# Reordering the last token steps of a fused audio tower: the last tile's norm, the routing maxima and the one-hot rows

### What does this kernel compute?

```python
h = layer_norm(einsum(layer_norm(x_patches, g1, b1), W) + b, g2, b2)   # 64 x 23 tokens of 512
h = h + attn(_layernorm(h))      # x + rmsnorm of a state-space layer with one step per token
h = h + ffn(_layernorm(h))       # the routed part below

scores = softmax(xf @ w_cls.T)                       # 64 outputs: 32 experts, 32 "zero" ones
_, topk_idx = top_k(scores + bias, 8)
w = scores[topk_idx]; w = w / (w.sum(-1) + EPS) * 1.5
routed = topk_idx < 32
w_r, w_z = where(routed, w, 0), where(routed, 0, w)
pos = place of the token in its expert's list        # up to CAP = 256 for each expert
gu = einsum(tokens of e, w_gate_up[e]); g, u = split(gu, 2)
y = einsum(silu(g) * u, w_down[e])
out = einsum(w_r, y of the token's experts) * (1 + w_z.sum(-1))
```

### What was edited?

On GpSimd, step 11 computes the root of tile 11's norm h before that of tile 9's norm o. On VectorE, step 11 gets its own order behind the routing total (`last_step`): the statistics, centring and scaling of tile 11 and the statistics of its h run first, then those of tile 9's norm o, and the one-hot preparation of tile 8 comes last. In steps 12 and 13 the maximum of the logits is taken before h2 is added, in step 12 before `norm_o.scale`. In step 14 the ranking of the last tile begins between the two one-hot rows of the tile before it.

```diff
--- before.py
+++ after.py
@@ -586,6 +586,12 @@
                 stand(pool)
                 pool.tensor_scalar(xf[t.slot(2)][0:R, D:ROW], wsel[0:R, 0:E], wfac[0:R, :], SCALE, ALU.mult, ALU.mult).then_inc(wts_ready, 1)
 
+            def rstd_o(t):
+                rstd(t, o_links, var_o_ready, mv_o[:, 1:2], 1e-5, ve_o, rs_o[t.slot(2)], rs_o_ready, mv_o[:, 0:1], nm_o, xf_ready)
+
+            def rstd_h(t):
+                rstd(t, h_links, var_h_ready, mv_h[:, 1:2], 1e-5, ve_h, rs_h, rs_h_ready, mv_h[:, 0:1], nm_h, hx_ready, rs1_h)
+
             def rstd_x(t):
                 rstd(t, x_links, var_x_ready, mv_x[:, 1:2], 1e-6, ve_x, rs_x, rs_x_ready, mv_x[:, 0:1], nm_x, x_normed)
 
@@ -597,8 +603,12 @@
                 rstd(s, t_links, var_t_ready, mv_t[:, 1:2], 1e-6, ve_t, rs_t, rs_t_ready)
                 if has(s + -2):
                     wait(pool, exp_done, (s + -2).n - 1)
-                rstd(s + -2, o_links, var_o_ready, mv_o[:, 1:2], 1e-5, ve_o, rs_o[s.slot(2)], rs_o_ready, mv_o[:, 0:1], nm_o, xf_ready)
-                rstd(s, h_links, var_h_ready, mv_h[:, 1:2], 1e-5, ve_h, rs_h, rs_h_ready, mv_h[:, 0:1], nm_h, hx_ready, rs1_h)
+                if final(s):
+                    rstd_h(s)
+                    rstd_o(s + -2)
+                else:
+                    rstd_o(s + -2)
+                    rstd_h(s)
                 if draining(s):
                     move_numbers(s + -4)
                 if draining(s) and s.off > TILES:
@@ -1176,10 +1186,9 @@
                 route.factor()
                 route.write()
 
-            def place_slots(slots, read=True):
-
-                if read:
-                    slots.read()
+            def place_slots(slots):
+
+                slots.read()
                 slots.high()
                 slots.low()
                 slots.hot_low()
@@ -1195,12 +1204,17 @@
 
             def drain(s, norm_o, route, slots):
 
-                if norm_o:
-                    norm_o.scale()
-                    norm_o.add()
                 if s.off <= TILES + 1:
-                    route.maximum()
-                    route.scale_maximum()
+                    if s.off == TILES:
+                        route.maximum()
+                        norm_o.scale()
+                        route.scale_maximum()
+                        norm_o.add()
+                    else:
+                        norm_o.scale()
+                        route.maximum()
+                        norm_o.add()
+                        route.scale_maximum()
                     norm_o.stats()
                     norm_o.aggregate()
                     rank(route)
@@ -1215,10 +1229,39 @@
                 if s.off == TILES + 2:
                     route.maximum()
                     route.scale_maximum()
-                    place_slots(Slots(s + -4), False)
-                    rank(route)
+                    before_last = Slots(s + -4)
+                    before_last.high()
+                    before_last.low()
+                    before_last.hot_low()
+                    route.invert()
+                    route.bias()
+                    before_last.hot_high()
+                    route.best()
+                    route.strike()
+                    route.choose()
                     route.weights()
                     place_slots(slots)
+
+            def last_step(s, norm_h, norm_o, route, slots):
+
+                norm_h.stats()
+                route.invert_total()
+                norm_h.aggregate()
+                low_xn(s + -1)
+                norm_h.centre()
+                norm_h.scale()
+                route.zero_weight()
+                norm_h.stats_of_h()
+                slots.read()
+                norm_h.aggregate_h()
+                norm_o.stats()
+                route.factor()
+                slots.high()
+                norm_o.aggregate()
+                route.write()
+                slots.low()
+                slots.hot_low()
+                slots.hot_high()
 
             def step(s):
 
@@ -1250,6 +1293,9 @@
                     route.choose()
                     route.weights()
                     route.total()
+                if final(s):
+                    last_step(s, norm_h, norm_o, route, slots)
+                    return
                 if norm_h:
                     norm_h.stats()
                 if route:
```

### Where does the old version spend its time?

One profiled execution on the slowest core, in us unless ns is written; L12 is line 12 of the kernel. 1 busy time (PEld: TensorE's weight loads), 2 busy tenths in 40 slices (PEclk: granted clock), 3 DMA queues, 4 the chain that ended last, 5 costly groups with the idle time before them and its releaser, 6 DMA issues.

```text
span 445.6 us, 7911 instructions
## 1 busy us (share of the span) xinstructions
PE 370.9 (83%) x1837; PEld 291.4 (65%) x1837; DVE 365.4 (82%) x790; ACT 278.7 (63%) x452; POOL 185.0 (42%) x306
## 2 busy tenths in 40 slices
PE   4899889999999998672599999999999999898000
PEld 4687768887777786451477777777777777666000
DVE  3999888999999987787599989998999999886032
ACT  3635446565655654354489988888888899875000
POOL 5312334544445433424826544545554465223200
PEclk9999999999999999885699999999999999999755
DMA  8993876565212110111399999999999999983598
GB/s 274 335 233 98 315 226 206 173 185 170 82 63 72 49 49 33 42 61 40 86 301 322 377 373 339 325 358 343 351 366 379 357 331 362 359 253 50 98 422 342
DMA packets 50009, 102.48 MB, mean 230 GB/s; under 512 B 6731, under 2 KB 7371, under 8 KB 49968
## 3 DMA queue, kind: packets, MB, share of 16 engines
q1 hardware_dynamic: 42496, 90.68, 58.0%
q0 software_dynamic: 6752, 11.15, 12.0%
q10 hardware_dynamic: 720, 0.21, 0.2%
HBM read 88.40 MB, written 19.32 MB: 242 GB/s over the span
## 4 chain that ended last, share of the span: by engine, by line
PE 29%; DVE 11%; issue 6%; DMA 5%; ACT 4%; SPq 1%; ACTq 1%; POOLq 0%; DVEq 0%
PE bank L1724 17%; PE bank L1748 8%; DMA ring<-odd_sums 3%; ACT w_hi L887 3%; PE bank L1708 2%; PE bank L1733 2%; DVE m_all L1434 2%; DVE w_lo L1439 1%; DVE xn L1428 1%; DMA sums<-xt,row_idx 1%; ACT late L899 1%; DVE w_lo L1434 1%; DMA small<-token_rows,slot_row 1%; SPq L500 1%; DVE xnT_lo L1449 1%
## 5 line engine op out<-in xcount | busy, mean ns | idle before, releaser
L1434 DVE TENSOR_TENSOR w_lo<-ring,w_hi 128x1024 fp32r<-128x1024 f32 x38 | 46.3, 1218 | 2.8 <-DMA small<-token_rows,slot_row 2.8
L1439 DVE TENSOR_TENSOR w_lo<-ring,w_hi 128x1024 fp32r<-128x1024 f32 x37 | 45.0, 1216 | 0.0
L1434 DVE TENSOR_TENSOR m_all<-ring,m_all 128x1024 fp32r<-128x1024 f32 x36 | 43.8, 1217 | 0.7 <-ACT m_all L881 0.7
L1724 PE MATMUL bank<-m_all,late 128*128 128x512 f32 x144 | 41.1, 407 | 1.2 <-issue 1.2
L887 ACT CAST w_hi<-ring 128x1024 fp32r<-128x1024 f32 x37 | 38.5, 1040 | 0.0
L881 ACT CAST w_hi<-ring 128x1024 fp32r<-128x1024 f32 x38 | 38.1, 1057 | 0.0
L881 ACT CAST m_all<-ring 128x1024 fp32r<-128x1024 f32 x36 | 36.1, 1057 | 1.4 <-DMA ring<-in_L_ffn_w_gate_up_dram 1.2
L629 POOL DMA_INDIRECT small<-token_rows,slot_row x24 | 29.3, 1222 | 10.7 <-issue 10.7
L1560 PE MATMUL bank<-m_all,late 128*128 128x512 f32 x96 | 27.2, 428 | 5.7 <-ACT late L724 5.7
L1724 PEld LDWEIGHTS bank<-m_all,late 128*128 128x128 f32 x144 | 25.7, 188 | 7.2 <-issue 1.6
L1449 DVE TENSOR_TENSOR xnT_lo<-bank,late 128x256 fp32r<-128x256 f32 x37 | 15.7, 424 | 16.1 <-ACT late L899 15.7
(11 more groups left out here) (268 smaller groups left out, 1042.7 us busy)
## 6 DMA issues: line engine op xcount, KB each, us to landing
ring<-in_L_ffn_w_gate_up_dram SPq DMA_DIRECT2D x37, 1024.0 KB, 9.4
ring<-in_L_ffn_w_down_dram SPq DMA_DIRECT2D x37, 512.0 KB, 11.0
xt<-in_x_dram SPq DMA_DIRECT2D x53, 64.0 KB
sums<-h SPq DMA_DIRECT2D x12, 256.0 KB, 2.2
odd_sums<-h SPq DMA_DIRECT2D x12, 256.0 KB, 3.3
token_rows<-xf SPq DMA_DIRECT2D x11, 272.0 KB, 2.3
ring<-sums SPq DMA_DIRECT2D x4, 736.0 KB, 8.1
ring<-odd_sums SPq DMA_DIRECT2D x4, 736.0 KB, 9.4
```

What stands on the lines that cost most here:

```text
L1434: dve.tensor_tensor(wgu_lo[u][:, half, :], wgu[w][:, half, :], wgu_hi[u][:, half, :], ALU.subtract).then_inc(wgu_lo_ready, 1)
L1439: dve.tensor_tensor(wdn_lo[u], wdn[w], wdn_hi[u], ALU.subtract).then_inc(wdn_lo_ready, 1)
L1724: last = pe.matmul(p_gu[u][:, :], (xeT_lo if part == 1 else xeT)[u][:, k, :], (wgu_lo if part == 2 else wgu_hi)[u][:, k, :], start=(part = ...
```

### What were the times without the change?

| | before |
|---|---|
| time, median of 3 runs | 449.5 us (448.77 to 449.55) |
| profiled execution: time, span | 447.65 us, 445.6 us |
| PE busy | 370.9 us (83%) |
| DVE busy | 365.4 us (82%) |
| ACT busy | 278.7 us (63%) |
| POOL busy | 185.0 us (42%) |
| last tile's norm statistics mv_h, start | 184.28 us |
| last tile's hot_lo, start | 205.56 us |
| first transposes of gathered rows on PE, start | 215.17 us |

### Did it help?

New time over old: 1.0037, so close to no change.

| | before | after |
|---|---|---|
| median of 22 runs | 449.62 us | 450.91 us |
| ratio after / before | | 1.0037, 95% interval 1.002 to 1.0054 |
| profiled execution: time, span | 447.65 us, 445.6 us | 451.44 us, 449.4 us |

The change makes the kernel slower, by about 1.3 us between the medians. The two profiled spans differ by 3.8 us, which is more: 2.54 us of that lies ahead of the statistics st_t of tile 11, up to which both kernels run the same order (st_t starts at 178.93 us before and at 181.47 us after). From here on, times of the relay are therefore counted from st_t of the same execution, written "st_t + x".

The account below looks back on a forecast made before the run. A relay of short dependent steps for the last tiles, near 179 to 206 us, was taken to bound the end: 1.85 us lost less 0.8 given back, near 1.1 us slower, 450.6 us, range 449.5 to 451.7.

Parts of the forecast that it names:

- VectorE resumes 1.6 to 2.1 us late: Token step 11: rs_a of tile 10 moves from 187.20 to about 188.9 us, so VectorE goes on 1.6 to 2.1 us later.
- GpSimd's two roots of 1.75 and 1.35 us: GpSimd, step 11: tile 11's h root runs 183.25 to 185.0 us, then tile 9's o root lasts 1.35 us to 186.4.
- The net: Whole relay: 1.85 us lost in step 11 less 0.8 us given back, near 1.1 us slower, 450.6 us.
- the two examples that the prediction gave of a stretched step: GpSimd root steps before the change, nm_o 0.84 us and ve_h 0.46 us, showing that one-hot comparisons beside them may stretch a step.
- The drain gives back 0.8 us: Steps 12 to 14 on VectorE: filled waits and gaps return 0.4, 0.25 and 0.15 us, 0.8 us in all.
- the maximum of step 12 in the wait: VectorE, step 12: the maximum fills part of the wait for rs_a of tile 10, about 0.4 us with the gap behind it.
- the same in step 13: VectorE, step 13: the same gap is filled by the maximum, giving back 0.25 us.
- a ranking gap in step 14: VectorE, step 14: one gap in the ranking is filled, giving back 0.15 us.
- the shift passes to the end: Behind the relay: table, first gather and expert matmuls start when it ends, so any shift reaches the kernel's end.
- The strongest rival: Step 11: tile 9's xf does not hold tile 11's xn; 1.4 us plus 0.8 gained, 447.5 us; chance of faster 0.13.

### Why was the prediction right?

**The main cause: ScalarE works in order, and its next task was made late.** The change brings the last tile's (tile 11's) norm statistics 1.3 us forward on VectorE and lets GpSimd compute their reciprocal root first. For that, tile 9's statistics and root go to the back, and nm_o of tile 9, the last step of its root, comes 3.36 us later (at 7.81 instead of 4.45 us after the start of tile 11's statistics). ScalarE's program, which the change leaves alone, has xf of tile 9 (needs nm_o) ahead of the square of tile 10 and of xn of tile 11. So xn of tile 11 came 1.81 us later instead of earlier, and VectorE, which needs the root of tile 10's square to go on, resumed 2.00 us later. With xf of tile 9 moved behind those two on ScalarE and all else of the change kept, VectorE resumed only 0.36 us later than before the change. So ScalarE's order makes 1.64 us of the 2.00; the other 0.36 us are GpSimd's, which still computed the root of tile 10's square behind that of tile 9. The kernel took 449.58 us then, against 449.92 us before, measured beside it (ratio 0.9959 to 1.0007); the change took 450.91 us against 449.62 us (1.002 to 1.0054).

**VectorE resumes 1.6 to 2.1 us late: right, 2.00 us.** The step was worked out from GpSimd's two roots of 1.75 and 1.35 us one behind the other. They took 1.68 us (ve_h at 185.88 us to the last step's end at 187.58 us, with the gap behind it 1.77 us) and 1.63 us (ve_o at 187.65 to nm_o's end at 189.28 us): the second was stretched where VectorE made its one-hot rows beside it, as the prediction allowed. The net was reckoned with 1.85 us, 0.15 too little. Of the two examples that the prediction gave of a stretched step, only ve_h (0.46 us) ran beside one-hot rows; nm_o (0.84 us) ran beside the scaling of h.

**Which half of step 11 costs: both.** With GpSimd's order put back and VectorE's kept, VectorE resumed 1.12 us late. So 1.12 us come from tile 9's statistics running late on VectorE, and 0.88 us from the swap on GpSimd behind them; the swap by itself was not run.

**The drain gives back 0.8 us: right with its order alone, 0.59 us inside the change.** The prediction had 0.4 us for the maximum of step 12 in the wait, 0.25 for the same in step 13 and 0.15 for a ranking gap in step 14. With the new order of steps 12 to 14 alone, the list of slots (slot_row), which closes VectorE's part, came 0.81 us earlier (0.41, 0.19 and 0.21 us by step) and the expert stage began 0.68 us earlier; the kernel took 448.56 us, a ratio of 0.9961 (0.9939 to 0.9983) to the kernel before. By time alone that is 1.4 us, more than the relay shows, with an interval of 0.8 to 2.7 us; where the rest comes from stays open.

**The net: near 1.1 us slower, 450.6 us forecast; 450.91 us measured. The gain of step 12 is the term that did not hold.** VectorE resumes 2.00 us late and has 0.41 us back when the ranking of tile 9 begins (exinv of step 12). A wait that the prediction did not name then takes 0.36 us more: the position counts of tile 9 stand behind tile 11's mix (the matmuls of the state-space layer) in TensorE's order, and VectorE needs them just ahead of its one-hot rows. TensorE's timeline before the change, from the transposes of tile 11's xn to these counts:

```profile
187.12 1.11 PE L1521 MATMUL bank<-ident,xn 128*128 128x128 f32 x4 [2.71 <-ACT xn L749]
188.90 3.78 PE L1560 MATMUL bank<-m_all,late 128*128 128x512 f32 x8 [0.68 <-ACT late L724]
192.48 1.26 PE L1560 MATMUL bank<-m_all,xnT_lo 128*128 128x512 f32 x4
193.58 0.19 PE L1580 MATMUL bank<-mask,before 128*128 128x32 bf16 x1
```

After the change:

```profile
191.46 1.11 PE L1567 MATMUL bank<-ident,xn 128*128 128x128 f32 x4 [4.78 <-ACT xn L759]
193.25 3.78 PE L1606 MATMUL bank<-m_all,late 128*128 128x512 f32 x8 [0.68 <-ACT late L734]
196.82 1.41 PE L1606 MATMUL bank<-m_all,xnT_lo 128*128 128x512 f32 x4
198.07 0.19 PE L1626 MATMUL bank<-mask,before 128*128 128x32 bf16 x1
```

VectorE reads the counts, first before and then after the change:

```profile
193.83 0.19 DVE L1145 SCALAR_TENSOR_TENSOR kept<-bank,mask 128x32 f32<-128x32 f32 x1
...
198.32 0.19 DVE L1155 SCALAR_TENSOR_TENSOR kept<-bank,mask 128x32 f32<-128x32 f32 x1 [0.27 <-PE bank L1628]
```

The counts come 1.95 us later, counted from the start of tile 11's statistics (16.60 instead of 14.65 us): 1.81 us from the mix's later start, 0.14 us from its slower end. VectorE reads them 0.25 us behind their start in both, so of step 12's 0.41 us only 0.05 us pass. With the drain's order alone they passed whole, but there the counts came at 14.03 us: TensorE ran the transposes of xn in 0.66 us, at a granted clock of 1.00, where before the change they took 1.11 us at 0.50, with the same order ahead of them. With the counts at 14.65 us, the gain of step 12 would have been near nothing there too (an estimate from these places).

Steps 13 and 14 give back 0.31 and 0.23 us, so the list of slots comes 1.41 us late, where the prediction's terms make 1.05 us. Another 0.18 us are added from there to the gathered rows, a stretch that took 4.88 to 5.06 us in the six profiled kernels, least before the change: 2.00 - 0.41 + 0.36 - 0.31 - 0.23 + 0.18 = 1.59 us. From the gathered rows to the end the profiled executions took 230.43 us before and 230.10 us after, and 229.72 to 233.18 us in all six, so that the shift passes to the end is borne out by the medians alone. Their 1.3 us (0.9 to 2.4 us by the interval) cannot tell 1.05 from 1.59 us; that 450.6 us came so near is in part luck.

**The strongest rival, that the forward norm comes through to the end, failed twice.** Its condition was that xn of tile 11 is not held by xf of tile 9; it was: its own nm_h was there at 187.21 us, and it started at 190.60 us, behind xf and the square. And when it was not held, with xf moved behind it on ScalarE and xn 3.34 us earlier, tile 11's matmuls began 9.57 us after the start of its statistics, against 11.78 with the change and 9.97 before: 2.2 and 0.4 us earlier, not 3.34. They then waited 1.79 us for VectorE to empty the PSUM bank of tile 10.

**The clock of TensorE has little part in the relay's loss.** The longer pause of TensorE (4.78 us ahead of xn's transposes instead of 2.71 us) hardly made the matmuls behind it slower: the first eight of tile 11's mix took 3.78 us in both executions, at a granted clock of 0.50, the 1.2 GHz level, and the last four 1.41 instead of 1.26 us. Over the runs the mean granted clock is 0.928 with the change and 0.932 before it; what this difference costs in time is not shown.

### What carries over to other kernels?

Bringing one task forward on two engines is worth nothing while a third engine, working in order, holds an older task ahead of it that the same move made late: write down for each engine the order in which it will meet the tasks, and follow the displaced task, not only the favoured one. Here half of the change was a gain of 0.4% and the other half a loss of 0.5%; timed together they read as one small loss, and only running each half alone told them apart. Filling a wait with work that must be done anyway (a maximum ahead of a late operand) brings that engine forward, but only as far as its next operand is there: here 0.36 of 0.41 us were lost again to counts that stood behind late matmuls.

### What did the runs show of the hardware?

GpSimd's smallest operations lengthened in these places, where a VectorE operation with two tensors in SBUF ran beside them, and ended just behind it. After the change, the steps at 187.18 and 187.65 us took 0.40 and 0.52 us, where the same steps otherwise take 0.22 us; hot_lo and hot_hi ran on VectorE from 187.07 to 188.10 us, and the second step ended at 188.17 us. Before the change ve_h (0.46 us, end at 185.10) ended 0.07 us behind hot_hi (185.03), and nm_o (0.84 us instead of 0.27, end at 183.38) 0.16 us behind the scaling of h (183.22). The Trainium skill, page "SBUF — State Buffer", section "Who interferes with whom", says that such a VectorE instruction contends with a GpSimd instruction that reads SBUF; these ends agree. Beside xnT_lo, which has one of its inputs in PSUM, ve_t took 0.21 us as elsewhere (182.68 us after the change). The power step is an exception: with GpSimd's order put back it took 0.72 us instead of 0.56 and ended at 187.53 us, 0.17 us ahead of hot_hi.

The granted clock inside the relay is not the same from execution to execution. From 200.5 to 205 us it was 0.57 in the longest execution with GpSimd's order put back and 0.93 with the whole change, and the same logits took 1.97 instead of 1.10 us. One execution's relay is therefore no better than about 1 us behind such a place, and the runs must decide.
